# Forming the low parts of W1 on TensorE and ScalarE in a graph-attention and mixture-of-experts kernel on eight cores

## Chip, cores and metric

One Trainium2 chip, all eight cores, one launch. Each core takes 16 of the 128 graphs and every core holds all the weights. The metric is the device time in microseconds of the slowest core.

## What is computed

Per graph of 128 nodes with 128 features: a graph attention layer with a residual, then a mixture of 8 experts of which each node uses its best 2, with a residual.

```python
def _L0_gnn_ref(h, adj, W, a, gamma, beta):      # h = layernorm(x)
    Wh = jnp.matmul(h, W)
    s1 = einsum('bnf,f->bn', Wh, a1)             # a1, a2: halves of a
    s2 = einsum('bnf,f->bn', Wh, a2)
    e = leaky_relu(s1[:, :, None] + s2[:, None, :], 0.2)
    attention = softmax(where(adj > 0, e, NEG), axis=2)
    h_prime = jnp.matmul(attention, Wh)
    return gelu(layernorm(h_prime) * gamma + beta)

def _L0_ffn_ref(x, gamma, beta, Wr, br, W1, b1, W2, b2):
    xn = layernorm(x) * gamma + beta
    top_vals, top_idx = top_k(xn @ Wr + br, 2)   # 8 experts
    w_full = softmax(top_vals) spread over the 8 experts
    for e in range(8):
        y += (gelu(xn @ W1[e] + b1[e]) @ W2[e] + b2[e]) * w_full[..., e, None]

x = x + _L0_gnn_ref(layernorm(x), adj, ...)      # x: (128, 128, 128) f32
x = x + _L0_ffn_ref(layernorm(x), ...)           # W1: (8, 128, 256)
```

## The kernel before

The 16 graphs of a core go in five blocks of 2, 3, 4, 4 and 3 graphs (`BLOCKS`). Each block runs through named stages: `norm_stats`, `mask`, `normalise`, `node_scores`, `values`, `scores`, `softmax`, `probT`, `mix`, `project`, `affine` (the attention), then `ffn_stats`, `ffn_norm`, `logits`, `gates`, `gatesT`, `bias_term`, and for each of the 8 experts `up` (first product and gelu) and `down` (second product and gated sum). The dictionary `PROGRAM` holds, for each of TensorE, ScalarE, VectorE and GpSimd, the order of these stages written out word by word; `stage.block` or `up.block.expert`. Each engine works its list strictly in order, and semaphores join the lists. The first two blocks ("early") take `values` as a product of the normalised rows with `W_Wa`, which is W with two more columns, W times a.

The first product of an expert is done in three products of rounded operands (fp32r): W1 low part times xn high part (L822), W1 high times xn high (L823), W1 high times xn low (L828). The high part of W1 is a ScalarE copy that rounds (`split_W1_hi`, L467), in four parts of two experts; the low part is a VectorE subtraction (`split_low`, L284, stage `split_W1_lo`). Three PSUM banks take the first products, two take the second products. All other products (L790 second product, L875 values, L920 project, L932 logits) are plain f32, each of them two instructions in the trace; transposes (L832) are one.

W times a: TensorE spreads the row a over the partitions (`spread_a`, L844), VectorE multiplies with W and sums (stage `W_a`, L585 and L588), behind `norm_stats.1` in its list. `warm` (L839) is a product of the identity with itself into a bank that nothing reads; the list has six. TensorE's list begins with `spread_a.0`. `turn_rows` transposes the columns W a and the rows b1 for later use; ScalarE copies both out (L475, L477), and the first `up` waits for that.

The DMAs of x, adj, W1, b1, b2, the small FFN tensors and W2 are issued by SP in this order, then x and adj of blocks 2 to 4; those of W, a and the GNN's gamma and beta by ScalarE. The square roots are GpSimd powers (L365).

## Times and profile before

| | us |
|---|---|
| median of 3 runs | 151.57 (151.04 to 152.34) |
| the profiled execution, its own time | 151.06 |
| span of its slowest core, core 0 | 148.9 |
| spans of all cores | 146.4 to 148.9 |
| PE, DVE, ACT, POOL busy on core 0 | 134.3, 104.8, 79.9, 41.6 |
| mean granted TensorE clock, core 0 and core 1 | 0.954 and 0.965 |

The span goes from the first to the last instruction of a core. A granted clock of 1.0 stands for 2.4 GHz, 0.5 for 1.2 GHz.

### The profile page before, as it was taken

The page shows a single profiled execution, that of the slowest core. Times are in us where ns is not written, and L with a number is a line of the kernel's source. Part 1 is how long each engine was busy: PE and PEld are TensorE (multiplying, and loading weights), DVE is VectorE, ACT ScalarE, POOL GpSimd, SP SyncE. Part 2 cuts the span into 40 slices and gives each one's busy share as a digit, 9 for nine tenths or more (in the row PEclk, how much of TensorE's full clock was granted, in tenths as well). Part 3 has the DMA queues.
Part 4 walks back from the last instruction along what each step waited for, and adds up shares of the span by engine and source line. Part 5 has one row for each costly group of instructions (what it writes and reads, how often), then busy time and mean ns, then how long its engine had stood idle before and what let it go on. Part 6 is the DMA issues. An engine that isn't in the chain of part 4 may idle for free.

```text
span 148.9 us, 2930 instructions; the slowest of 8 cores (146.4 to 148.9 us)
## 1 busy us (share of the span) xinstructions
PE 134.3 (90%) x930; PEld 125.1 (84%) x930; DVE 104.8 (70%) x462; ACT 79.9 (54%) x159; POOL 41.6 (28%) x74
## 2 busy tenths in 40 slices
PE   0759357999999999999999999999999999999991
PEld 0548245999998999999899899999988999999991
DVE  0376998958998999998897684494866069516633
ACT  3024863376679472984941989461286522625050
POOL 5220123839235743332235303020340202000000
PEclk9999855589999999999999999999999999999999
DMA  3789970000000100000010000000200000100001
GB/s 88 156 246 211 260 208 0 0 0 4 2 0 7 37 0 0 4 0 0 2 53 4 0 0 0 7 0 2 70 0 0 4 0 0 51 24 0 0 0 53
DMA packets 8916, 5.57 MB, mean 37 GB/s; under 512 B 947, under 2 KB 8390, under 8 KB 8902
## 3 DMA queue, kind: packets, MB, share of 16 engines
q1 hardware_dynamic: 8752, 5.33, 13.5%
q8 instruction: 7, 0.11, 0.4%
q10 hardware_dynamic: 150, 0.07, 0.2%
q14 instruction: 7, 0.06, 0.1%
HBM read 4.34 MB, written 1.05 MB: 36 GB/s over the span
## 4 chain that ended last, share of the span: by engine, by line
PE 78%; DVE 9%; DMA 4%; issue 2%; ACT 2%; POOL 1%; SPq 1%; DVEq 0%; ACTq 0%
PE y_bank L790 36%; PE hid_bank L822 10%; PE hid_bank L823 10%; PE hid_bank L828 10%; DMA x_in<-x_dram 4%; PE bank_a L932 3%; DVE acc L562 2%; PE bank_b L920 2%; PE bank_b L832 2%; PE bank_a L832 2%; PE bank_c L907 1%; PE y_bank L875 1%; ACT L457 1%; PE bank_c L875 1%; PE y_bank L832 1%
## 5 line engine op out<-in xcount | busy, mean ns | idle before, releaser
L457 ACT ACTIVATE hid<-hid_bank,b_sb 128x384 f32<-128x384 f32 (+2 forms) x80 | 45.1, 602 | 34.9 <-PE hid_bank L828 32.8
L790 PE MATMUL y_bank<-W_sb,hid 128*128 128x128 f32 x504 | 60.6, 275 | 0.0
L790 PEld LDWEIGHTS y_bank<-W_sb,hid 128*128 128x128 f32 x504 | 59.0, 192 | 0.5
L562 DVE SCALAR_TENSOR_TENSOR acc<-y_bank,gate,acc 128x128 f32<-128x128 f32 x126 | 36.1, 344 | 19.3 <-PE y_bank L790 18.8
L822 PE MATMUL hid_bank<-xn_hi,W_lo 128*128 128x384 f32 (+2 forms) x80 | 30.7, 384 | 0.2 <-ACT hid L457 0.2
L823 PE MATMUL hid_bank<-xn_hi,W_hi 128*128 128x384 f32 (+2 forms) x80 | 28.8, 360 | 0.0
L828 PE MATMUL hid_bank<-xn_lo,W_hi 128*128 128x384 f32 (+2 forms) x80 | 27.9, 359 | 0.0
L822 PEld LDWEIGHTS hid_bank<-xn_hi,W_lo 128*128 128x128 f32 x80 | 16.1, 201 | 1.9 <-ACT hid L457 0.5
L828 PEld LDWEIGHTS hid_bank<-xn_lo,W_hi 128*128 128x128 f32 x80 | 15.9, 200 | 1.4
L823 PEld LDWEIGHTS hid_bank<-xn_hi,W_hi 128*128 128x128 f32 x80 | 16.1, 201 | 0.9
L428 POOL TENSOR_TENSOR xn_lo<-xn,xn_hi 128x384 fp32r<-128x384 f32 (+2 forms) x5 | 5.6, 1123 | 19.3 <-ACT xn L529 19.3
L434 POOL TENSOR_TENSOR top_exp<-e_base,top_gap 128x3 f32<-128x3 f32 (+2 forms) x5 | 4.4, 882 | 16.7 <-DVE top_gap L718 16.7
L764 DVE TENSOR_TENSOR acc<-bank_a,x 128x384 f32<-128x384 f32 (+2 forms) x5 | 2.9, 579 | 6.6 <-PE bank_a L946 6.6
L497 ACT ACTIVATE prob<-score,neg_max 128x128 f32<-128x128 f32 x16 | 6.2, 391 | 2.3 <-DVE neg_max L652 2.3
L395 POOL TENSOR_TENSOR x_Wa<-x_norm,Wa 128x512 f32<-128x512 f32 (+1 forms) x6 | 7.0, 1185 | 1.5 <-DVE x_norm L568 1.5
L413 POOL TENSOR_TENSOR x<-x_in,h_act 128x384 f32<-128x384 f32 (+1 forms) x4 | 4.6, 1146 | 8.4 <-ACT h_act L517 8.4
L568 DVE TENSOR_SCALAR y_norm<-x,mv_f,rstd_f 128x128 f32<-128x128 f32 x16 | 4.5, 343 | 3.3 <-POOL rstd_f L365 3.3
L545 DVE BATCH_NORM_STATS2 st_a<-x_in 128x6 f32<-128x128 f32 x16 | 3.6, 280 | 4.4 <-DMA x_in<-x_dram 4.4
L517 ACT ACTIVATE h_act<-h_affine 128x384 f32<-128x384 f32 (+2 forms) x5 | 2.7, 544 | 6.7 <-DVE h_affine L682 6.7
L404 POOL TENSOR_TENSOR scale_h<-mv_h,sum_eps 128x3 f32<-128x3 f32 (+2 forms) x5 | 1.0, 198 | 18.6 <-DVE mv_h L549 18.5
L568 DVE TENSOR_SCALAR x_norm<-x_in,mv_a,rstd_a 128x128 f32<-128x128 f32 x16 | 4.6, 342 | 1.6 <-POOL rstd_a L365 1.4
L527 ACT ACTIVATE xn_hi<-bank_a,ffn_beta_sb,ffn_gamma_sb 128x384 fp32r<-128x384 f32 (+2 forms) x5 | 3.4, 690 | 2.9 <-PE bank_a L832 2.9
(126 smaller groups left out, 172.4 us busy)
## 6 DMA issues: line engine op xcount, KB each, us to landing
W_sb<-L_ffn_W_dram SPq DMA_DIRECT2D x4, 256.0 KB, 7.3
x_in<-x_dram SPq DMA_DIRECT2D x2, 256.0 KB, 7.6
adj_in<-adj_dram SPq DMA_DIRECT2D x2, 256.0 KB, 6.3
out_dram<-acc SPq DMA_DIRECT2D x2, 256.0 KB, 2.3
x_in<-x_dram SPq DMA_DIRECT2D x2, 192.0 KB, 5.6
adj_in<-adj_dram SPq DMA_DIRECT2D x2, 192.0 KB, 5.4
out_dram<-acc SPq DMA_DIRECT2D x2, 192.0 KB, 2.0
x_in<-x_dram SPq DMA_DIRECT2D x1, 128.0 KB, 3.2
```

Of the source, the lines that this page charges most:

```text
L395: ins = g.tensor_tensor(x_Wa[q][:, r, 0:n, :], x_norm[q][:, 0:n, :], Wa[:, r:r + 1, :].to_broadcast([128, n, D]), ALU.mult)
L413: g.tensor_tensor(x1[q][:, 0:n, :], x_in[b][:, :, :], h_act[q][:, 0:n, :], ALU.add).then_inc(r_x1, 1)
L428: g.tensor_tensor(xn_lo[q][:, 0:n * N], xn[q][:, 0:n * N], xn_hi[q][:, 0:n * N].bitcast(F32), ALU.subtract).then_inc(f_lo, 1)
L457: a.activation(hid[e % NH][:, h, 0:tokens], hid_bank[m % NHB][:, 0:tokens], ACT.Gelu, bias=b1_sb[:, m:m + 1]).then_inc(act[m], 1)
L497: ins = a.activation(prob[q][:, j, :], score[q][:, j, :], ACT.Exp, bias=neg_max[q][:, j:j + 1], accum_out=prob_sum[q][:, j:j + 1])
L562: ins = v.scalar_tensor_tensor(acc[q][:, j, :], down_at(b, e, j), gate[q][:, j, e:e + 1], acc[q][:, j, :], ALU.mult, ALU.add)
L568: ins = v.tensor_scalar(dst[:, j, :], src[j], mv[:, j, 0:1], rstd[:, j:j + 1], ALU.subtract, ALU.mult)
L790: ins = t.matmul(down_at(b, e, j), hid[e % NH][:, h, cols], W2_sb[:, e * HH + h, :], start=(h == 0), stop=(h == HH - 1))
L822: t.matmul(dst, W1_lo[:, e, cols], xn_hi[q][:, 0:tokens], start=True, stop=False)
L823: t.matmul(dst, W1_hi[:, e, cols], xn_hi[q][:, 0:tokens], start=False, stop=False)
L828: t.matmul(dst, W1_hi[:, e, cols], xn_lo[q][:, 0:tokens], start=False, stop=True).then_inc(up[m], 1)
L832: ins = t.transpose(ap[:, j * 128:(j + 1) * 128], src[j], ident[:, :])
```

## The change

Five things are done:

- `split_W1_lo` leaves VectorE. TensorE's new stage `lift_W1` multiplies the identity with a part of W1 (128x512, f32) and adds minus the identity times the part's rounded high part (fp32r), into `bank_a`; ScalarE copies the bank with rounding into `W1_lo`. The first `ffn_norm` waits for all four, since it uses the same bank.
- W a: the row `a_row`, its spreading and VectorE's two instructions go. a is loaded as two columns of 128 values by two DMAs from ScalarE's queue; TensorE transposes W (`turn_W`), ScalarE copies it, TensorE multiplies (`W_a`), ScalarE copies the two columns.
- VectorE makes minus the identity at its start.
- 32 `warm` products in place of six: ten ahead of all else, the others strewn among the stages up to `logits.0`.
- All four orders are rewritten. For block 0, ScalarE now has three `split_W1_hi` and one `split_W1_lo` ahead of `softmax.0`, and VectorE has `normalise.1` and both masks ahead of `scores.0` and `norm_stats.2` ahead of `ffn_norm.0`. In the blocks behind, the same stages interleave in a different order.

```diff
 "PE": """
-  spread_a.0 spread_gnn.0 node_scores.0 warm.0 warm.0 values.0 warm.0 node_scores.1 scores.0 warm.0 values.1
-  scores.1 probT.0 project.0 probT.1 project.1 turn_rows.0 ffn_norm.0 warm.0 warm.0 logits.0 up.0.0 up.0.1
-  up.0.2 up.0.3 gatesT.0 down.0.0 down.0.1 bias_term.0 up.0.4 up.0.5 down.0.2 up.0.6 down.0.3 up.0.7 scores.2
-  ffn_norm.1 down.0.4 down.0.5 logits.1 up.1.0 down.0.6 probT.2 down.0.7 mix.2 up.1.1 up.1.2 gatesT.1
+  warm.0 warm.1 warm.2 warm.3 warm.4 warm.5 warm.6 warm.7 warm.8 warm.9 turn_W.0 W_a.0
+  node_scores.0 warm.10 warm.11 values.0 spread_gnn.0 warm.12 warm.13 scores.0 warm.14 node_scores.1 lift_W1.0
+  warm.15 values.1 scores.1 lift_W1.1 probT.0 warm.16 warm.17 warm.18 project.0 warm.19 lift_W1.2 warm.20
+  warm.21 probT.1 warm.22 warm.23 warm.24 warm.25 turn_rows.0 warm.26 lift_W1.3 warm.27 warm.28 project.1
+  ffn_norm.0 warm.29 warm.30 warm.31 logits.0 up.0.0 up.0.1 up.0.2 up.0.3 gatesT.0 down.0.0 bias_term.0 up.0.4
+  down.0.1 up.0.5 down.0.2 up.0.6 down.0.3 up.0.7 scores.2 ffn_norm.1 down.0.4 down.0.5 logits.1 up.1.0
...
-  bias_term.4 up.4.4 up.4.5 down.4.2 down.4.3 down.4.4 down.4.5 up.4.6 up.4.7 down.4.6 down.4.7
+  bias_term.4 up.4.2 up.4.3 down.4.0 down.4.1 up.4.4 up.4.5 down.4.2 up.4.6 up.4.7 down.4.3 down.4.4 down.4.5
+  down.4.6 down.4.7
 "ACT": """
-  node_scores.0 spread_gnn.0 split_W1_hi.0 values.0 node_scores.1 softmax.0 split_W1_hi.1 probT.0
-  split_W1_hi.2 values.1 softmax.1 affine.0 split_W1_hi.3 probT.1 turn_rows.0 ffn_norm.0 up.0.0 up.0.1 up.0.2
-  gatesT.0 up.0.3 affine.1 up.0.4 up.0.5 up.0.6 up.0.7 ffn_norm.1 softmax.2 probT.2 up.1.0 up.1.1 mix.2
+  turn_W.0 W_a.0 node_scores.0 values.0 spread_gnn.0 split_W1_hi.0 split_W1_hi.1 node_scores.1 split_W1_hi.2
+  split_W1_lo.0 softmax.0 split_W1_hi.3 probT.0 split_W1_lo.1 values.1 softmax.1 affine.0 split_W1_lo.2
+  probT.1 split_W1_lo.3 ffn_norm.0 turn_rows.0 up.0.0 up.0.1 up.0.2 up.0.3 gatesT.0 affine.1 up.0.4 up.0.5
 "DVE": """
-  norm_stats.0 normalise.0 norm_stats.1 W_a.0 mask.0 normalise.1 values.0 mask.1 scores.0 values.1
-  split_W1_lo.0 scores.1 probT.0 project.0 split_b2.0 probT.1 affine.0 split_W1_lo.1 ffn_stats.0 split_W1_lo.2
-  split_W1_lo.3 ffn_norm.0 norm_stats.2 mask.2 project.1 logits.0 gates.0 affine.1 normalise.2 bias_term.0
-  down.0.0 down.0.1 ffn_stats.1 down.0.2 node_scores.2 ffn_norm.1 down.0.3 scores.2 down.0.4 down.0.5
+  norm_stats.0 normalise.0 norm_stats.1 values.0 normalise.1 mask.0 mask.1 scores.0 values.1 split_b2.0
+  scores.1 probT.0 project.0 affine.0 ffn_stats.0 norm_stats.2 ffn_norm.0 mask.2 probT.1 project.1 logits.0
+  gates.0 affine.1 normalise.2 bias_term.0 down.0.0 ffn_stats.1 down.0.1 down.0.2 node_scores.2 ffn_norm.1
 "POOL": """
-  norm_stats.0 norm_stats.1 project.0 ffn_stats.0 ffn_norm.0 split_b2.0 logits.0 project.1 norm_stats.2
+  norm_stats.0 norm_stats.1 split_b2.0 project.0 ffn_stats.0 norm_stats.2 ffn_norm.0 logits.0 project.1
...
-            scalar.dma_start(a_row[:, :], gnn_a.rearrange("k o -> o k")).then_inc(a_loaded, 16)
+            for r in range(2):
+                scalar.dma_start(a_cols[:, r:r + 1], gnn_a[r * D:(r + 1) * D, :]).then_inc(a_loaded, 16)
...
+                if stage == "turn_W":
+                    scalar.wait_ge(W_turned, 1)
+                    a.copy(WT[:, :], hid_bank[1][:, 0:128]).then_inc(WT_copied, 1)
+                if stage == "W_a":
+                    scalar.wait_ge(Wa_product, 1)
+                    a.copy(Wa_cols, hid_bank[1][:, 128:130]).then_inc(Wa_ready, 1)
+                if stage == "split_W1_lo":
+                    scalar.wait_ge(W1_lifted, b + 1)
+                    a.copy(W1_lo[:, part_rows(b), :], one_bank(bank_a)).then_inc(W1_lo_ready, 1)
...
+            dve.wait_ge(ident_ready, 1)
+            v.tensor_scalar(neg_ident[:, :], ident[:, :], -1.0, None, ALU.mult).then_inc(neg_ready, 1)
...
-                    v.tensor_tensor(W_a[:, :, :], hid_bank[1][:, 0:2 * D].rearrange("p (r d) -> p r d", r=2),
-                                    W_sb.unsqueeze(1).to_broadcast([128, 2, D]), ALU.mult).then_inc(W_a_ready, 1)
-                    v.tensor_reduce(Wa_cols, W_a[:, :, :], AX_X, ALU.add).then_inc(Wa_ready, 1)
-                if stage == "split_W1_lo":
-                    split_low(v, dve, b)
...
+                if stage == "turn_W":
+                    pe.wait_ge(w_loaded, 16)
+                    t.transpose(hid_bank[1][:, 0:128], W_sb, ident[:, :]).then_inc(W_turned, 1)
+                if stage == "W_a":
+                    pe.wait_ge(WT_copied, 1)
+                    pe.wait_ge(a_loaded, 32)
+                    t.matmul(hid_bank[1][:, 128:130], WT[:, :], a_cols[:, :], start=True, stop=True).then_inc(Wa_product, 1)
+                if stage == "lift_W1":
+                    pe.wait_ge(W1_hi_ready, b + 1)
+                    pe.wait_ge(neg_ready, 1)
+                    need(pe, W1_lo_ready, b)
+                    t.matmul(one_bank(bank_a), ident[:, :], W1_sb[:, part_rows(b), :], start=True, stop=False)
+                    t.matmul(one_bank(bank_a), neg_ident[:, :], W1_hi[:, part_rows(b), :], start=False, stop=True
+                             ).then_inc(W1_lifted, 1)
...
                 if stage == "ffn_norm":
                     pe.wait_ge(f_norm, b + 1)
+                    if b == 0:
+                        pe.wait_ge(W1_lo_ready, W1_PARTS)
```

## Rows read from the trace of the kernel before

**Rows 1.** The page, 40 slices of 3.7 us: granted TensorE clock in tenths.
```profile
PEclk9999855589999999999999999999999999999999
```
**Rows 2.** Cores: span and mean granted clock of the core that ended first.
```profile
core 1: 146.4 us, clock 0.965
```
**Rows 3.** Core 0 by stretch: length, busy of each engine, PEclk, DMA share, GB/s.
```profile
26.60:31.10 4.50, 4.50 (x21) 4.49 (x22) 4.01 (x27) 2.44 (x6) 3.83 (x6) 0.50 0.00 0
44.00:144.60 100.60, 100.35 (x736) 94.97 (x736) 70.66 (x324) 56.87 (x102) 24.65 (x30) 1.00 0.03 10
```
**Rows 4.** Timeline of TensorE, core 0: start, length, line, operation; idle before, releaser.
```profile
9.83 1.21 PE L875 MATMUL bank_c<-W_Wa,x_normT 128*128 128x130 f32 x4 [1.74 <-DVE W_Wa L588]
...
25.75 1.02 PE L932 MATMUL bank_a<-Wr_sb,xn 128*128 128x8 f32 x4 [0.32 <-ACT xn L529]
26.62 0.56 PE L822 MATMUL hid_bank<-xn_hi,W_lo 128*128 128x256 f32 x1
...
31.71 1.95 PE L790 MATMUL y_bank<-W_sb,hid 128*128 128x128 f32 x16
33.42 0.37 PE L946 MATMUL bank_a<-b_parts,gateT 96*128 96x256 f32 x1
33.62 0.28 PE L822 MATMUL hid_bank<-xn_hi,W_lo 128*128 128x256 f32 x1
33.74 0.28 PE L823 MATMUL hid_bank<-xn_hi,W_hi 128*128 128x256 f32 x1
```
**Rows 5.** Timeline of VectorE, core 0.
```profile
7.89 0.68 DVE L545 BATCH_NORM_STATS2 st_a<-x_in 128x6 f32<-128x128 f32 x3 [1.39 <-DMA x_in<-x_dram]
...
10.18 0.86 DVE L568 TENSOR_SCALAR x_norm<-x_in,mv_a,rstd_a 128x128 f32<-128x128 f32 x3 [0.30 <-POOL rstd_a L365]
...
21.37 1.26 DVE L284 TENSOR_TENSOR W_lo<-W_sb,W_hi 128x512 fp32r<-128x512 f32 x2
23.23 0.60 DVE L568 TENSOR_SCALAR y_norm<-x,mv_f,rstd_f 128x128 f32<-128x128 f32 x2 [0.59 <-POOL rstd_f L365]
23.75 0.86 DVE L545 BATCH_NORM_STATS2 st_a<-x_in 128x6 f32<-128x128 f32 x4
...
27.11 0.17 DVE L707 TENSOR_TENSOR logits<-bank_a,br_sb 128x16 f32<-128x16 f32 x1
...
29.95 0.17 DVE L757 TENSOR_TENSOR gate_parts<-gate,gate_parts 128x16 f32<-128x16 f32 x1
```
**Rows 6.** Timeline of TensorE, core 1: the same product twice.
```profile
9.48 0.63 PE L839 MATMUL hid_bank<-ident 128*128 128x128 f32 x2
...
10.71 0.39 PE L839 MATMUL hid_bank<-ident 128*128 128x128 f32 x2
```
**Rows 7.** DMA issues, core 0: size, median us from issue to landing.
```profile
W_sb<-L_ffn_W_dram SPq DMA_DIRECT2D x4, 256.0 KB, 7.3
...
ffn_gamma_sb<-L_ffn_gamma_dram SPq DMA_DIRECT2D x1, 0.5 KB, 4.6
```
**Rows 8.** Timeline of ScalarE, core 0.
```profile
14.12 0.40 ACT L497 ACTIVATE prob<-score,neg_max 128x128 f32<-128x128 f32 x1 [1.50 <-DVE neg_max L652]
...
18.46 1.28 ACT L517 ACT_TABLE_LOAD   x1
...
28.07 1.33 ACT L457 ACTIVATE hid<-hid_bank,b_sb 128x256 f32<-128x256 f32 x3 [2.38 <-PE hid_bank L828]
...
44.62 0.59 ACT L507 COPY probT<-bank_b 128x512 f32<-128x512 f32 x1 [0.75 <-PE bank_b L832]
```
**Rows 9.** Timeline of GpSimd, core 0: two square roots (L365) and their preparation (L420).
```profile
5.13 0.72 POOL L365 TENSOR_TENSOR rstd_a<-rstd_a,half_power 128x2 f32<-128x2 f32 x1
...
21.55 0.54 POOL L420 TENSOR_SCALAR rstd_f<-mv_f 128x2 f32<-128x2 f32 x1 [2.59 <-DVE mv_f L549]
22.17 1.02 POOL L365 TENSOR_TENSOR rstd_f<-rstd_f,half_power 128x2 f32<-128x2 f32 x1
...
36.99 0.20 POOL L420 TENSOR_SCALAR rstd_f<-mv_f 128x3 f32<-128x3 f32 x1
```

More of the change, by code:

```diff
@@ L51 @@
-        ffn_norm.2 down.1.4 down.1.5 logits.2 down.1.6 probT.3 down.1.7 mix.3 up.2.0 project.3 up.2.1 gatesT.2
-        up.2.2 bias_term.2 down.2.0 down.2.1 down.2.2 up.2.3 up.2.4 up.2.5 up.2.6 scores.4 ffn_norm.3 down.2.3
-        up.2.7 down.2.4 logits.3 probT.4 down.2.5 mix.4 up.3.0 down.2.6 up.3.1 project.4 gatesT.3 down.2.7
-        bias_term.3 down.3.0 down.3.1 up.3.2 up.3.3 up.3.4 down.3.2 up.3.5 up.3.6 up.3.7 ffn_norm.4 down.3.3
-        down.3.4 down.3.5 logits.4 down.3.6 up.4.0 down.3.7 up.4.1 up.4.2 up.4.3 gatesT.4 down.4.0 down.4.1
@@ new lines @@
+        ffn_norm.0 warm.29 warm.30 warm.31 logits.0 up.0.0 up.0.1 up.0.2 up.0.3 gatesT.0 down.0.0 bias_term.0 up.0.4
+        down.0.1 up.0.5 down.0.2 up.0.6 down.0.3 up.0.7 scores.2 ffn_norm.1 down.0.4 down.0.5 logits.1 up.1.0
+        down.0.6 down.0.7 probT.2 up.1.1 down.1.0 mix.2 gatesT.1 up.1.2 bias_term.1 project.2 up.1.3 up.1.4 down.1.1
+        down.1.2 up.1.5 down.1.3 down.1.4 up.1.6 up.1.7 scores.3 ffn_norm.2 down.1.5 down.1.6 logits.2 down.1.7
+        probT.3 up.2.0 mix.3 up.2.1 gatesT.2 up.2.2 project.3 bias_term.2 up.2.3 down.2.0 up.2.4 down.2.1 scores.4
@@ L71 @@
-        down.0.0 down.0.1 ffn_stats.1 down.0.2 node_scores.2 ffn_norm.1 down.0.3 scores.2 down.0.4 down.0.5
-        norm_stats.3 mask.3 logits.1 gates.1 normalise.3 down.0.6 down.0.7 probT.2 project.2 bias_term.1 affine.2
-        down.1.0 node_scores.3 down.1.1 ffn_stats.2 down.1.2 down.1.3 ffn_norm.2 norm_stats.4 scores.3 down.1.4
-        normalise.4 down.1.5 down.1.6 logits.2 probT.3 gates.2 project.3 down.1.7 affine.3 bias_term.2 down.2.0
-        down.2.1 node_scores.4 down.2.2 ffn_stats.3 ffn_norm.3 mask.4 scores.4 down.2.3 down.2.4 down.2.5 logits.3
@@ new lines @@
+        gates.0 affine.1 normalise.2 bias_term.0 down.0.0 ffn_stats.1 down.0.1 down.0.2 node_scores.2 ffn_norm.1
+        down.0.3 scores.2 down.0.4 down.0.5 norm_stats.3 down.0.6 logits.1 gates.1 down.0.7 probT.2 mask.3
+        normalise.3 bias_term.1 down.1.0 project.2 affine.2 down.1.1 down.1.2 ffn_stats.2 down.1.3 node_scores.3
+        ffn_norm.2 down.1.4 scores.3 down.1.5 down.1.6 logits.2 gates.2 norm_stats.4 normalise.4 down.1.7 probT.3
+        project.3 bias_term.2 affine.3 node_scores.4 down.2.0 down.2.1 mask.4 ffn_stats.3 scores.4 ffn_norm.3
@@ L79 @@
+        down.2.2 down.2.3 down.2.4 probT.4 logits.3 gates.3 down.2.5 down.2.6 project.4 affine.4 ffn_stats.4
+        ffn_norm.4 bias_term.3 down.2.7 down.3.0 logits.4 down.3.1 down.3.2 down.3.3 down.3.4 down.3.5 gates.4
+        bias_term.4 down.3.6 down.3.7 down.4.0 down.4.1 down.4.2 down.4.3 down.4.4 down.4.5 down.4.6 down.4.7
     """,
     "POOL": """
-        norm_stats.0 norm_stats.1 project.0 ffn_stats.0 ffn_norm.0 split_b2.0 logits.0 project.1 norm_stats.2
-        affine.1 normalise.2 ffn_stats.1 ffn_norm.1 logits.1 norm_stats.3 normalise.3 project.2 affine.2 ffn_stats.2
@@ L83 @@
[L83 removed]
+        norm_stats.0 norm_stats.1 split_b2.0 project.0 ffn_stats.0 norm_stats.2 ffn_norm.0 logits.0 project.1
+        affine.1 normalise.2 ffn_stats.1 ffn_norm.1 norm_stats.3 logits.1 normalise.3 project.2 affine.2 ffn_stats.2
+        ffn_norm.2 logits.2 norm_stats.4 normalise.4 project.3 affine.3 ffn_stats.3 ffn_norm.3 logits.3 project.4
         affine.4 ffn_stats.4 ffn_norm.4 logits.4
```

50 lines of the change are left out of this document (19 added, 31 removed).

## The prediction

> **What bounds the kernel now.** I read the page's clock slices first [rows 1], then the cores [rows 2], then core 0, the slowest, by stretch [rows 3], and then each engine's timeline of its first 45 us. The span falls in two. From 44 to 144.6 TensorE is busy for 100.35 of 100.6 us [rows 3]: there is nothing to gain there but by fewer products, and the change takes none away. Behind 144.6 stand 4.3 us of last sums and the store, untouched. So the end is the time at which the products of block 0 begin, plus their work. Block 0's first product starts at 26.62 [rows 4], and up to there TensorE mostly waits for a chain through all engines. Second, the granted clock falls to 1.2 GHz at about 17 and is back at 2.4 GHz at about 31 [rows 1]: the first 4.5 us of dense products run at half speed, 21 of them at 0.214 us each [rows 3], where the same form later takes 33.74 - 33.62 = 0.12 [rows 4]. Core 1 has the higher mean clock, 0.965, and ends at 146.4 [rows 2], but it had also come earlier to its first product, so not all of the 2.5 us is clock.
>
> **The chain to the first product, core 0.** I follow the new lists with durations of before and ask at each stage which wait ends last.
>
> *W times a.* Before, `values.0` waited for VectorE's sum until 9.83 [rows 4], since that sum stood behind the statistics of x of block 1, which landed at 7.89 [rows 5]. Ten warming products come first now: two instructions each, 0.63 us for the pair at 1.2 GHz and 0.39 at 2.4 [rows 6]; less the shared fill the pace is about 0.43 or 0.22, so they end at 6.1 at the latest if they start at 1.6 (my reading of when the identity is ready). Transposing, copying and multiplying take about another 1.2, so `values.0` starts near 8.1, 1.7 earlier. This buys little: `scores.0` now stands behind `normalise.1` on VectorE, which waits for GpSimd's root and runs from 10.18 to 11.04 as before [rows 5], then two masks and 1.5 us of score work: maxima at 13.2. The two column DMAs bring 256 pieces of 4 bytes. A DMA of that shape landed 4.6 us after its issue [rows 7], thus near 6.5; up to about 8.5 it costs nothing, as `normalise.1` covers it. For the traffic beside x I take 0.2, from 0 to 0.5.
>
> *Softmax and project.* `softmax.0` now stands behind three high parts and one low part of W1 on ScalarE. The parts were issued by 4.8 and land in 7.3 [rows 7], so by about 12. `lift_W1` does not occur before. An f32 product of 128 columns is two instructions of 0.11 (16 of them fill 31.71 to 33.42 [rows 4]); with 512 columns that is 4 x 0.224 = 0.9, the fp32r one four times a 128-column share of 0.06, 0.2: 1.1 us at 2.4 GHz, 2.2 at 1.2 GHz. The first lift runs from 11.4 to 12.7, its ScalarE copy of 128x512 takes 0.59 [rows 8], and `softmax.0` starts at 13.35 instead of 14.12 [rows 8]. These 0.8 us are given back: the second lift stands ahead of `probT.0` and three warming products ahead of `project.0`, so project ends at 16.8, as before. Then `softmax.1` ends near 18.3 and the gelu table behind it, 1.28 us, was what block 0's gelu waited for before, from 18.46 [rows 8]: 0.1 to 0.2 us gained. VectorE has lost 0.68 us of W1 work in that place, which lay beside this table load and gives nothing.
>
> *Root and norm.* Here the change pays. While VectorE did two W1 parts (1.26 us at 21.37 [rows 5]), GpSimd's preparation took 0.54 and its root 1.02; without such company the same kinds took 0.20 and 0.72 [rows 9]. Without the W1 work the pair is 0.64 shorter. Now `norm_stats.2` lies in that place (0.86 [rows 5] and about 0.4 more), ending 22.4, which lets `y_norm` start at 22.4 instead of 23.23 [rows 5]: 0.8 earlier. If GpSimd is blocked by these statistics too, 0.5 of it goes. The last lift and its copy end at 22.4 and do not hold `ffn_norm.0`, the transposes of which begin at 23.05. That is a tight place: at 1.2 GHz the lifts end 2 to 4 us later.
>
> The Trainium skill, "SBUF — State Buffer", section "Who interferes with whom", says that a VectorE instruction with two SBUF inputs contends with a GpSimd instruction that reads SBUF; by that rule the 0.64 is a wait for W1's subtraction, and statistics with one input would not bring it back.
>
> *To the first product.* Transposes and logits (1.02 [rows 4]) at 2.4 GHz save about 0.7. In their wake `turn_rows.0` on ScalarE (0.5 us of copies) now stands behind `ffn_norm.0`, and the first product waits for it: start at 25.1 instead of 26.62, **1.5 earlier**.
>
> *The first four experts.* Before, 26.62 to 31.6. At full clock TensorE would need 24 x 0.12 = 2.9. ScalarE then binds: eight gelus of about 0.43 (1.33 for three [rows 8]) from 25.9 are done at 29.3. The gates' work on VectorE takes 27.11 to 30.12 before [rows 5], 3.0 us from the logits; now from 25.4, behind `project.1`, to 28.4. So `gatesT.0` starts near 28.4 instead of 31.6, `down.0.0` (0.9) follows, ScalarE's copy of the gates is at 29.5, and `bias_term.0` starts at 29.55. It started at 33.42 [rows 4], but with `down.0.1` ahead of it, 0.9: 32.5. So **3.0 earlier** here, 1.5 of it from the clock.
>
> *Behind it.* TensorE's work is the same to the end. Until `ffn_norm.1` it has 6.0 us; the chain of block 1 (gelu, GpSimd's x add, its 2.5 us of products, root, VectorE) ends by my count at 35.8, just in time. In the steady stretch only 0.25 us is idle, so new orders can only keep it or lose. ScalarE at 57 of 100 us and VectorE at 71 [rows 3] leave room, and I find no `up` or `down` whose bank or buffer is late. I take 0; up to 1.5 is my bound for stalls.
>
> **The sum.** 148.9 - 3.0 + 0.2 = 146.1 of span. Profiled: 151.06 against a span of 148.9, so 2.2 more: 148.3. The median of the runs shown is 0.5 above that execution: **148.8 us**, 1.8% faster. A measurement of this kernel tells about 1% from no change.
>
> **Rivals.**
>
> - *The clock falls again all the same.* Some six transposes, `project.1` and a dozen scattered warming products are all that TensorE has beside the lifts between 17 and 25. If it falls near 17 as before, lifts 2 and 3 take 2.2 each, the last copy is at 23.6, `project.1` ends at 25, transposes, logits and the first product at 27.5, 0.9 late; the dense products run at half speed as before. Span 149.8, time 152.5. For it: before, the fall came with products and transposes present. Against: the work there grows from 5 to about 8 us. Chance 0.14. The Trainium skill, "TensorE: Matmul & The Clock Gate", section "Part 4: PE-mode transpose", says that a transpose does not count as activity for the clock; by that rule the plain warming products and the lifts must hold it alone, and this rival gains.
> - *The slower side: cold through the head.* Lifts 0 and 1 stand in TensorE's queue ahead of `values.1` and `probT.0`. If the clock is low there, each costs 1.1 more, the warming products 0.2 each; I count `project.0` at 21.2 instead of 16.8, the first product near 30.1, 3.5 late. Time 155.1. It decides where the clock is not up by 11.4, when the first lift starts. Core 1 had it by 10.71 [rows 6] with less work ahead. The ten products from 1.6 on speak against. Chance 0.07.
> - *The new orders stall.* A late buffer in blocks 1 to 4 or block 1 not ready at 35.9: up to 1.5 of the 2.8 is lost, 149.5 to 151.2. Chance 0.13.
> - *More is gained*, since in the likeliest case I charged the tight places: 147 or under, 0.06.
>
> The likeliest keeps 0.60, with its own range of 147.4 to 149.8. The range of 147.0 to 152.0 holds it, the stalls and part of the first rival. Faster by over 1% (below 150.05): 0.60 + 0.06 and a third of the stalls, 0.70. Slower by over 1% (above 153.1): the cold head and a tail of the first rival, 0.10. The rest, 0.20, within.
>
> **What would show it.** Right: granted clock 1.0 in all slices behind the second; the first L822 at about 25 on the slowest core; the preparation and root of `rstd_f` at 0.2 and 0.7; gelus of block 0 back to back; `bias_term.0` near 29.6; TensorE without idle time behind 36. Wrong: clock slices at 5 between 17 and 31; pairs of `lift_W1` of 2 us with ScalarE waiting for them ahead of a softmax; TensorE waits with a releaser behind 44; `values.0` held by the columns of a.

## The result, and the profile after

| | before | after |
|---|---|---|
| median of the runs on the same chips, us | 151.68 (21 runs) | 151.18 (21 runs) |
| lowest and highest, us | 150.25, 152.87 | 147.59, 153.38 |
| ratio, 95% interval | | 0.984 [0.980, 0.988] |
| the profiled execution, us | 151.06 | 153.38 |
| spans of its cores, us | 146.4 to 148.9 | 143.5 to 151.3 |

A ratio here rests on the runs in which both dies had the same clock and length, 7 of 21 for this kernel, and six of the experiments below have one launch of 166 to 171 us with a low clock (down to 0.80) on the cores of one die, which counts in their medians but in no ratio and no count of core spans. But in this kernel the low clock of a core turned out to be the kernel's own doing, and the 7 runs are the seven shortest of the 21, so the two medians, 0.3% apart, belong beside the ratio. By the ratio the kernel is 1.6% faster; the other 14 launches took 149.87 to 153.38 us, where before took 150.25 to 152.87 in all. The profiled execution is the slowest of the 21.

The views were read in the order of before: the page, the cores, then TensorE's timeline, here on three cores instead of one. The page, which is that of core 1, has the granted clock in 40 slices of 3.8 us:

```profile
PEclk9975599999999999999999999999999999999999
```

The dip from 17 to 31 [rows 1] is gone, but on this core there is one from about 9 to 19. The cores of the same execution, span and mean granted clock:

```profile
core 0: 143.7 us, clock 1.000
core 1: 151.3 us, clock 0.966
...
core 4: 147.3 us, clock 1.000
```

Before, the eight lay within 2.5 us. Now they lie 7.8 us apart, though all run the same program on equal shares. Over all 21 runs, 168 core spans, the lowest is 143.3, the median 144.7, and 58 are over 146.9; 20 of the 21 runs have at least one such core, and the time is that of the slowest.

TensorE's timeline of **core 0** (start, length, line, operation; idle before, releaser):

```profile
1.57 4.35 PE L844 MATMUL hid_bank<-ident 128*128 128x128 f32 x20 [1.57 <-POOL ident L342]
...
10.22 1.02 PE L859 MATMUL bank_a<-W_sb,ident 128*128 128x512 f32 x2
10.68 0.79 PE L860 MATMUL bank_a<-W_hi,neg_ident 128*128 128x512 f32 x1
...
14.99 0.67 PE L937 MATMUL bank_b<-value,probT 128*128 128x128 f32 x4
...
23.78 0.36 PE L827 MATMUL hid_bank<-xn_hi,W_lo 128*128 128x256 f32 x1
...
27.26 0.27 PE L958 MATMUL bank_a<-ident,gate_parts 128*96 128x128 f32 x1
...
28.22 0.36 PE L965 MATMUL bank_a<-b_parts,gateT 96*128 96x256 f32 x1
```

The same on **core 1**, the slowest:

```profile
1.57 4.45 PE L844 MATMUL hid_bank<-ident 128*128 128x128 f32 x20 [1.57 <-POOL ident L342]
5.86 0.27 PE L848 MATMUL hid_bank<-ident,W_Wa 128*128 128x128 f32 x1
9.97 0.56 PE L853 MATMUL hid_bank<-a_cols,WT 128*128 128x2 f32 x2 [3.84 <-DMA a_cols<-L_gnn_a_dram]
...
16.36 1.92 PE L859 MATMUL bank_a<-W_sb,ident 128*128 128x512 f32 x2
...
31.39 0.36 PE L827 MATMUL hid_bank<-xn_hi,W_lo 128*128 128x256 f32 x1
```

And on **core 4**, in the middle:

```profile
1.58 4.63 PE L844 MATMUL hid_bank<-ident 128*128 128x128 f32 x20 [1.58 <-POOL ident L342]
6.00 0.42 PE L848 MATMUL hid_bank<-ident,W_Wa 128*128 128x128 f32 x1
...
13.20 1.48 PE L859 MATMUL bank_a<-W_sb,ident 128*128 128x512 f32 x2
...
27.23 0.36 PE L827 MATMUL hid_bank<-xn_hi,W_lo 128*128 128x256 f32 x1
```

The first product of block 0, at 26.62 before [rows 4], comes at 23.78, 31.39 or 27.23. Two instructions serve as thermometers. The identity half of the lift takes 1.02 at 2.4 GHz, 1.92 at 1.2 GHz, and 1.48 where the clock rises within it; the transpose of W behind the warming products takes 0.27 or 0.42. So the two late cores differ. **Core 4 was never warm**: its transpose takes 0.42, and the clock is up at about 13.7, twelve microseconds after the first product. **Core 1 was warm and lost it**: its transpose takes 0.27, as quick as can be, but then W times a stands at TensorE's head until 9.97 for the columns of a, and the products behind it are slow. The same core by stretch, columns as in rows 3:

```profile
8.00:10.00 2.00, 0.03 (x1) 0.06 (x1) 0.00 (x0) 0.00 (x0) 0.00 (x0) 0.78 0.92 256
10.00:12.00 2.00, 2.00 (x10) 2.00 (x11) 0.99 (x6) 0.53 (x2) 0.65 (x2) 0.50 0.76 243
```

TensorE stands idle, DMA engines are busy for 0.92, and the clock falls from 1.00 to 0.50. x of block 1 is as late on that core (VectorE's timeline):

```profile
10.15 0.68 DVE L560 BATCH_NORM_STATS2 st_a<-x_in 128x6 f32<-128x128 f32 x3 [3.67 <-DMA x_in<-x_dram]
```

The clock column tells the two kinds apart over all runs, since it shows a fall but not a late rise. Of the 49 spans from 146 to 148.5, 41 have a clock of 0.996 or more, like core 4. Of the 14 over 148.5, 11 have 0.966 to 0.977, a fall as on core 1; the other three have 1.000. The nine runs without such a long span took 147.59 to 150.13, the twelve with one 150.92 to 153.38.

On core 0 the head went as the prediction has it, and quicker. GpSimd's preparation and root, 0.54 and 1.02 before [rows 9], VectorE's `y_norm`, at 23.23 before [rows 5], and the eight gelus in a row, where three took 1.33 before [rows 8]:

```profile
20.04 0.19 POOL L420 TENSOR_SCALAR rstd_f<-mv_f 128x2 f32<-128x2 f32 x1 [2.45 <-DVE mv_f L564]
20.31 0.69 POOL L367 TENSOR_TENSOR rstd_f<-rstd_f,half_power 128x2 f32<-128x2 f32 x1
21.53 1.35 POOL L367 TENSOR_TENSOR rstd_a<-rstd_a,half_power 128x4 f32<-128x4 f32 x1
```
```profile
21.04 0.61 DVE L583 TENSOR_SCALAR y_norm<-x,mv_f,rstd_f 128x128 f32<-128x128 f32 x2
```
```profile
24.66 3.27 ACT L458 ACTIVATE hid<-hid_bank,b_sb 128x256 f32<-128x256 f32 x8 [1.06 <-PE hid_bank L833]
```

And the steady stretch, core 0 by stretch, columns as in rows 3: TensorE is busy for all of it.

```profile
36.00:138.00 102.00, 102.00 (x751) 96.91 (x750) 73.04 (x331) 59.74 (x112) 25.64 (x31) 1.00 0.03 10
```

### The profile page after: what moved, and what is told of

Its sections match the earlier page's. It is cut to its first block, busy times and chain, and to the rows that moved or that the text cites. A ratio compares the mean times of both kernels' runs of the same rounds, so it can differ in the third digit from the quotient of the medians.

```text
span 151.3 us, 3066 instructions; the slowest of 8 cores (143.5 to 151.3 us)
## 1 busy us (share of the span) xinstructions
PE 142.0 (94%) x995; PEld 131.6 (87%) x995; DVE 102.1 (67%) x457; ACT 81.5 (54%) x165; POOL 41.2 (27%) x74
## 4 chain that ended last, share of the span: by engine, by line
PE 89%; DMA 5%; DVE 1%; ACT 1%; ACTq 1%; issue 0%; DVEq 0%
PE y_bank L795 37%; PE hid_bank L827 10%; PE hid_bank L828 10%; PE hid_bank L833 10%; DMA a_cols<-L_gnn_a_dram 5%; PE hid_bank L844 4%; PE bank_a L859 3%; PE bank_b L937 2%; PE bank_b L837 2%; PE bank_a L951 2%; PE bank_c L924 2%; PE bank_a L837 1%; DVE acc L577 1%; PE y_bank L837 1%; PE hid_bank L870 1%; PE bank_a L860 1%
## 5 line engine op out<-in xcount | busy, mean ns | idle before, releaser
L828 PE MATMUL hid_bank<-xn_hi,W_hi 128*128 128x384 f32 (+2 forms) x80 | 27.8, 348 | 0.0
L833 PE MATMUL hid_bank<-xn_lo,W_hi 128*128 128x384 f32 (+2 forms) x80 | 27.1, 349 | 0.0
L827 PEld LDWEIGHTS hid_bank<-xn_hi,W_lo 128*128 128x128 f32 x80 | 15.1, 189 | 2.0 <-ACT hid L458 0.8
L833 PEld LDWEIGHTS hid_bank<-xn_lo,W_hi 128*128 128x128 f32 x80 | 14.9, 188 | 1.4
L828 PEld LDWEIGHTS hid_bank<-xn_hi,W_hi 128*128 128x128 f32 x80 | 15.2, 189 | 0.8
L844 PEld LDWEIGHTS hid_bank<-ident 128*128 128x128 f32 x64 | 11.7, 260 | 3.4 <-issue 1.6
L844 PE MATMUL hid_bank<-ident 128*128 128x128 f32 x64 | 12.8, 351 | 1.6 <-POOL ident L342 1.6
L687 DVE SCALAR_TENSOR_TENSOR h_affine<-h_gain,scale_h,gnn_sb 128x128 f32<-128x128 f32 x16 | 4.6, 345 | 1.0 <-POOL scale_h L367 1.0
```

The costliest lines, as they stand in the source:

```text
L827: t.matmul(dst, W1_lo[:, e, cols], xn_hi[q][:, 0:tokens], start=True, stop=False)
L828: t.matmul(dst, W1_hi[:, e, cols], xn_hi[q][:, 0:tokens], start=False, stop=False)
L833: t.matmul(dst, W1_hi[:, e, cols], xn_lo[q][:, 0:tokens], start=False, stop=True).then_inc(up[m], 1)
L844: t.matmul(hid_bank[NHB - 1][:, 0:128], ident[:, :], ident[:, :], start=True, stop=True)
```

## The experiments

Four theories stood after this, and the kernels were made to tell them apart. **Never warm**: on some cores ten warming products don't raise the clock. **Late columns** (D in the expectations): the wait for a makes late cores. **Little from the parts**: what quick cores gain is the clock alone, and the low parts, W a and the orders bring nothing. And it had to be shown what the **orders behind the head** are worth (the head is all that comes before the first product of block 0). None of the twelve kernels leaves a part of the computation out; a warming product writes to a bank that nobody reads.

### No warming products

```diff
 "PE": """
-  warm.0 ... warm.9 turn_W.0 W_a.0 node_scores.0 warm.10 warm.11 values.0 ...   (all 32 taken out)
+  turn_W.0 W_a.0 node_scores.0 values.0 ...
```

> The changed kernel without any of its 32 warming products; all else stays. Theory A (the gain is a clock that is up early and stays up): the lifts run at 1.2 GHz, 2.2 us each in place of 1.25, on all cores; the first L827-like product comes at 27 to 30 us instead of 23.8 on the best core, no core ends below 146, time 151 to 155 us. Theory B (the gain is VectorE's relief and the new orders, the clock comes by itself with the lifts' own work): the best cores stay at 144 to 145, time 149 to 150.

Measured: median 151.41 of 11 runs, ratio 1.001 [0.997, 1.004]. All the gain is gone, and so is the spread downward: no core of the runs is under 145.8. Core 0's first lift is at half speed again; its second, at 15.68, takes 1.02, so the clock comes there by itself, only late:

```profile
12.22 1.93 PE L865 MATMUL bank_a<-W_sb,ident 128*128 128x512 f32 x2
```

Without the warming products the lifts, W a and the new orders together are worth nothing.

### The ten ahead alone, after's other parts kept

```diff
-  node_scores.0 warm.10 warm.11 values.0 spread_gnn.0 warm.12 warm.13 scores.0 ...   (warm.10 to warm.31 taken out)
+  node_scores.0 values.0 spread_gnn.0 scores.0 ...
```

> The changed kernel with the ten warming products ahead, and none of the 22 strewn behind. Theory F: ten ahead give the same chance of an early rise; behind it the lifts and real products are 60 to 80 per cent of TensorE's time; if these hold the clock, the best cores come to 143.5 to 144 as before and nothing is lost; if they do not, clock slices of 5 to 8 appear between 17 and 30 and no core ends below 145.5, time 150.5 to 152.

Measured: median 151.46 of 10, ratio 0.998 [0.993, 1.002]. Clocks in the profiled execution are 0.954 to 0.988 and the page, that of core 4 (granted clock in 40 slices of 3.75 us), shows one dip from about 7 to 19 us and a second from 22 to 30:

```profile
PEclk9955598699999999999999999999999999999999
```

The strewn ones are as needed as those ahead. The lifts do not hold the clock alone: only 2 of 72 core spans have a clock of 0.996 or more. Those two are 143.0 and 142.8 us, under the lowest of the kernel after (143.3), which hints that the strewn products cost some tenths where the clock would hold without them.

### Before, with ten warming products ahead

```diff
 "PE": """
+  warm.0 warm.0 warm.0 warm.0 warm.0 warm.0 warm.0 warm.0 warm.0 warm.0
   spread_a.0 spread_gnn.0 node_scores.0 warm.0 warm.0 values.0 ...
```

> The kernel before with ten warming products ahead of its TensorE list, nothing else changed. Theory A: the clock is at 2.4 GHz from about 6 us on many cores, but between 13 and 25 there is as little TensorE work as before, so it falls near 17 and the dense products start at 1.2 GHz; only the early products gain, time 150.5 to 152, slices of clock at 5 again. Theory C (only the early rise matters, once up it stays): the slices stay at 9, spans fall by 2 us, time 149 to 149.8.

Measured: median 151.55 of 10, ratio 0.995 [0.991, 0.999]. The clock slices of the page, that of core 3 (3.7 us each):

```profile
PEclk9965955569999999999999999999999999999999
```

The clock falls where it fell before [rows 1], and on this core once more, between 7 and 15. Ten ahead of before's list buy 0.5%.

### The low parts back on VectorE, no lifts

```diff
-  if stage == "split_W1_lo": ... a.copy(W1_lo[:, part_rows(b), :], one_bank(bank_a))        # ScalarE
+  if stage == "split_W1_lo": ... v.tensor_tensor(W1_lo[...], W1_sb[...], W1_hi[...], ALU.subtract)   # VectorE
-  lift_W1.0 to lift_W1.3                                                                    # TensorE
```

> The changed kernel with the low parts of W1 by VectorE's subtraction again (one part behind values.1, one behind affine.0, two behind ffn_stats.0), no lifts on TensorE, no copies on ScalarE; warming products and all other orders as changed. Theory A with the clock staying up: TensorE's chain loses two lifts of 1.25 us ahead of values.1 and probT.0, VectorE gains 0.7 us ahead of scores.1 and 1.3 beside GpSimd's root (0.6 longer again): time within 0.7 us of the changed kernel, the lifts themselves buy next to nothing. Theory B (VectorE's relief is the gain): 1.5 to 2.5 us slower than the changed kernel, about that of before. If without the lifts TensorE's work is too thin, the clock falls between 17 and 25 and the time goes to 151 to 152 by that.

Measured: median 153.4 of 8, ratio 1.003 [0.997, 1.009]. GpSimd's preparation and root are slow again on core 3 (0.53 and 1.02). But this kernel lost the clock too, which falls between 26 and 33 on the slowest core (0.972 to 0.989 on the eight), most likely because the lifts were part of what kept TensorE busy. With two causes at once this run can price neither; both are taken up again below.

### a loaded as one row, its columns made by TensorE

```diff
-            for r in range(2):
-                scalar.dma_start(a_cols[:, r:r + 1], gnn_a[r * D:(r + 1) * D, :]).then_inc(a_loaded, 16)
+            scalar.dma_start(a_row[:, :], gnn_a.rearrange("k o -> o k")).then_inc(a_loaded, 16)
...
+                    for r in range(2):
+                        t.matmul(hid_bank[0][:, r:r + 1], a_row[:, r * D:(r + 1) * D], ones_row[:, 0:1], ...)
```

> The changed kernel with a loaded as one row of 1 KB by one DMA and turned into two columns by two one-row products and a ScalarE copy, in place of two DMAs of 128 pieces of 4 bytes. Theory D (the columns land late on some core of most runs, TensorE idles for up to 4 us at once behind its ten warming products, and the clock then comes late there): W_a ends near 7 on every core, no core ends above 148, time 148.5 to 149.5 in nearly all runs. Rival E (the late rise is a matter of where the ten products fall, not of a): some core still ends at 147.4 and others at 149 to 151 as often as before, median 150.5 to 151.3.

Measured: median 151.6 of 10 runs (148.56 to 151.69); no ratio is given, since it would rest on one run. The 80 spans fall into three levels: 40 cores at 143.9 to 145.4, 21 at 146.2 to 146.8, 19 at 149.4 to 149.6. Nine of ten runs hold a core of the third. TensorE's timelines of core 0 (144.2 us) and core 1 (149.6 us):

```profile
1.57 4.23 PE L845 MATMUL hid_bank<-ident 128*128 128x128 f32 x20 [1.57 <-POOL ident L343]
7.02 0.38 PE L858 MATMUL hid_bank<-a_cols,WT 128*128 128x2 f32 x2 [0.42 <-ACT WT L468]
10.72 1.02 PE L864 MATMUL bank_a<-W_sb,ident 128*128 128x512 f32 x2
...
24.28 0.36 PE L828 MATMUL hid_bank<-xn_hi,W_lo 128*128 128x256 f32 x1
```
```profile
1.57 4.64 PE L845 MATMUL hid_bank<-ident 128*128 128x128 f32 x20 [1.57 <-POOL ident L343]
7.98 0.58 PE L858 MATMUL hid_bank<-a_cols,WT 128*128 128x2 f32 x2 [0.42 <-ACT WT L468]
14.40 1.91 PE L864 MATMUL bank_a<-W_sb,ident 128*128 128x512 f32 x2
...
29.72 0.36 PE L828 MATMUL hid_bank<-xn_hi,W_lo 128*128 128x256 f32 x1
```

This is the cleanest pair of the study. No DMA holds TensorE on either core; W a waits 0.42 for the same copy on both. What differs is the clock: 0.38 against 0.58 for the same product, 1.02 against 1.91 for the lift, 5.4 us at the first product of block 0. x of block 1 also lands later on core 1 (8.32 against 5.96), but that is not the cause: core 7 has it at 5.83, and its first lift is as late and as slow (1.91 at 14.39, span 149.4). So "never warm" is a cause by itself, with no late data in it.

Of the late columns the run says two things. As the cause of all late cores they fall: without their two DMAs nine runs in ten take 151.5 us or more. As the cause of the one kind they stand: none of the 80 spans has a clock under 0.988, where after had 11 long ones at 0.966 to 0.977. The late cores that remain are longer than core 4 of after (149.5, not 147.3), as the clock comes up behind the first lift, at about 17 instead of 13.7. The middle level (0.988) is a third case: on core 5 the clock is up at 7.76 (the product with a takes 0.38) and falls within 10 to 11 us (0.65 there, 0.50 after), though TensorE is shown busy for all of 9 to 12.

### Six, then ten, more warming products ahead

```diff
 "PE": """
+  warm.0 warm.0 warm.0 warm.0 warm.0 warm.0
   warm.0 warm.1 warm.2 warm.3 warm.4 warm.5 warm.6 warm.7 warm.8 warm.9 turn_W.0 W_a.0
```

> The changed kernel with sixteen warming products ahead of its list in place of ten (38 in all). Theory F (the slowest core is one on which the clock did not rise behind the ten products, and the rest of the head at 1.2 GHz costs it 2.4 to 5.5 us): the sixteen run until 8.4 at the latest, the clock is up on every core then, each core pays 0.5 to 2 us more than the best ones pay now, all spans lie at 144 to 146.5 and the time is 147.5 to 149. Rival G (the late cores are set by DMA landing or by the order of the stages): spans as spread as with ten, up to 149 to 151, plus up to 2 us.

> Twenty warming products ahead. Theory F: the clock rises during them on every core, so the four more cost about 0.9 us at 2.4 GHz over sixteen, or little where x of block 1 is the later; spans 145 to 147, time 148.5 to 150, no core late. Rival G: 2 us above the sixteen and spans spread up to 151.

> The kernel with sixteen warming products ahead once more, for its interval. Theory F: 147.9 to 148.4 in nearly all runs, all cores at clock 1.0, ratio to the kernel before 0.977 to 0.983. If the first time was luck of the phase, runs at 149.5 to 151.5 turn up among them.

Measured: sixteen ahead, median 148.17 of 5, ratio 0.981 [0.974, 0.987]; the same again, 148.06 of 6, 0.982 [0.977, 0.987]. Twenty ahead, 149.01 of 5, 0.988 [0.980, 0.995]. In the second series with sixteen, 47 of 48 cores lie between 144.5 and 146.0, one at 147.5, and every clock is 1.000. Core 2 of it, and core 3 of the first series:

```profile
1.57 6.05 PE L854 MATMUL hid_bank<-ident 128*128 128x128 f32 x32 [1.57 <-POOL ident L352]
8.09 0.38 PE L863 MATMUL hid_bank<-a_cols,WT 128*128 128x2 f32 x2 [0.35 <-ACT WT L477]
11.79 1.02 PE L869 MATMUL bank_a<-W_sb,ident 128*128 128x512 f32 x2
...
25.35 0.37 PE L837 MATMUL hid_bank<-xn_hi,W_lo 128*128 128x256 f32 x1
```
```profile
24.65 0.36 PE L837 MATMUL hid_bank<-xn_hi,W_lo 128*128 128x256 f32 x1
```

This is the test of "never warm". The products ahead fill 6.05 us on this core, and 5.34 to 6.79 over the sixteen cores of the two traces, instead of 4.26 to 4.63 after; everything behind starts later than on core 0 of after (25.35 against 23.78 at the first product), the quick cores lose a microsecond (median 145.2, where a quarter of after's are at 144.0 or under), and the kernel gains 3 us on after's median, because almost no core stays behind: 2 of 80 spans are over 147, and no clock is under 0.999. One of those two, 147.5, makes a run of 149.56, so the runs of 149.5 to 151.5 that would speak for luck have not gone altogether, and no trace shows what held that core. Whether late columns do harm here the two traces don't show, as no core in them waits for the columns. Twenty go past the point: they cost their length on every core (145.7 to 147.0 in the profiled execution). By its medians sixteen ahead is the fastest of the three: 148.06 against 151.23 for before in the same series, and 151.18 for after. By the ratios it can't be told from after (0.982 and 0.984), since after's ratio leaves out the runs with late cores that sixteen ahead does away with.

### After's head, before's orders behind it

```diff
 "PE", "ACT": after's list up to logits.0 / turn_rows.0, then before's from up.0.0
 "DVE", "POOL": after's list up to affine.1, then before's from affine.1
```

> The changed kernel with the orders of the kernel before from up.0.0 on (TensorE, ScalarE) and from affine.1 on (VectorE, GpSimd); the head, the lifts and the warming products as changed. Theory (the rewritten orders behind the head do nothing, since TensorE is busy all the time in either): best cores at 143.5 to 144.5, spans by core as with the changed kernel, time within 0.5 us of it. Rival (the new orders carry part of the gain): best cores at 145 to 146, 1 to 2 us slower.

Measured: median 151.97 of 10, ratio 0.998 [0.994, 1.003]. The lower quartile of the core spans is 144.9 where after has 144.0. To set the head aside, I take a core with a quick head: on core 3 the first product of block 0 is at 24.04 and the last product of all at 141.25, 117.2 us; on core 0 of after 23.78 and 140.03, 116.25. Core 3 of this kernel, then core 0 of after:

```profile
24.04 0.36 PE L836 MATMUL hid_bank<-xn_hi,W_lo 128*128 128x256 f32 x1
...
43.04 0.44 PE L836 MATMUL hid_bank<-xn_hi,W_lo 128*128 128x384 f32 x1 [0.20 <-ACT hid L467]
...
141.25 0.61 PE L804 MATMUL bank_c<-W_sb,hid 128*128 128x128 f32 x4
```
```profile
140.03 0.61 PE L795 MATMUL bank_c<-W_sb,hid 128*128 128x128 f32 x4
```

After has no wait with a releaser there. All cores agree: from the first product of block 0 to the end of the span they take 120.8 to 121.0 us here, whatever their head was like, and 119.9 to 120.2 in after. So the new orders are worth 0.9 us. Of it 0.34 is idle time of TensorE between the two points (0.43 against 0.09), nearly all of it before 50, in the crossing from block 0 to block 1; where the rest lies is not shown.

### Sixteen ahead, low parts on VectorE, five warming products for each lift

```diff
-  lift_W1.0 ... lift_W1.3
+  warm.0 warm.0 warm.0 warm.0 warm.0   (in place of each)
   split_W1_lo on VectorE as above
```

> Sixteen warming products ahead, the low parts of W1 by VectorE's subtraction again (placed as in the run with the low parts on VectorE), and five warming products (1.1 us at 2.4 GHz) where each lift stood. TensorE's load is that of the changed kernel, its arithmetic for W1 is gone. Theory A (a lift is worth as much as any other filler for the clock; moving the subtraction off VectorE brings the 0.7 us beside GpSimd's root and some of the 0.6 us ahead of scores.1): clock 1.0 on nearly all cores, spans 0.7 to 1.5 us above those with sixteen ahead and lifts, 145.3 to 147.3, time 148.8 to 149.7. Rival B (the relief of VectorE is most of the gain): above 150.5. Rival H (the lifts cost as much as they bring): 148.2 as with sixteen ahead.

Measured: median 150.79 of 4, ratio 0.999 [0.993, 1.005], against 148.06 for the kernel with the lifts. On 19 of 32 cores the clock is under 0.999, down to 0.977, so the filler did not hold it quite as the lifts do, and 2.7 us is too high a price for the low parts alone. A matched pair gives a better one. Core 1 here (clock 1.0, span 146.0) and core 3 of the first series with sixteen ahead (144.6) have products ahead of the same length, 5.36 and 5.34 us; the first products of block 0 come at 26.04 and 24.65, 1.4 apart, and what is behind takes 120 us on both. On core 1 VectorE and GpSimd meet again as before:

```profile
20.92 1.26 DVE L607 TENSOR_TENSOR W_lo<-W_sb,W_hi 128x512 fp32r<-128x512 f32 x2
23.29 0.57 DVE L591 TENSOR_SCALAR y_norm<-x,mv_f,rstd_f 128x128 f32<-128x128 f32 x2
```
```profile
26.04 0.36 PE L840 MATMUL hid_bank<-xn_hi,W_lo 128*128 128x256 f32 x1
```
```profile
21.09 0.53 POOL L432 TENSOR_SCALAR rstd_f<-mv_f 128x2 f32<-128x2 f32 x1 [2.57 <-DVE mv_f L572]
21.71 1.02 POOL L379 TENSOR_TENSOR rstd_f<-rstd_f,half_power 128x2 f32<-128x2 f32 x1
```

Taking W1's subtraction off VectorE is thus worth 1.4 us, the 0.67 of root and preparation (1.55 against 0.88) among it. That price holds for the new orders only. They put `norm_stats.2` ahead of `y_norm` too, so that `y_norm` starts at 23.29 though the root has ended at 22.73; before's own order has these statistics behind it, and what that gives is in the next run.

The same trace shows what late data cost where the clock does not fall. On core 0 the columns of a come 1.19 us late and x of block 1 lands at 9.67:

```profile
9.22 0.35 PE L866 MATMUL hid_bank<-a_cols,WT 128*128 128x2 f32 x2 [1.19 <-DMA a_cols<-L_gnn_a_dram]
...
28.14 0.36 PE L840 MATMUL hid_bank<-xn_hi,W_lo 128*128 128x256 f32 x1
```

Its clock is 1.000, its span 148.2; core 6, with longer products ahead (6.69 against 6.35 us) and no such wait, has the first product at 27.36 and 147.3. On core 7, with a wait of 2.08, the span is 148.2 as well, where cores 1 to 3 with about the same products ahead are at 146.0 to 146.2. Sixteen products ahead kept the clock through these waits, but not the time.

### Before, with its clock held by 51 warming products

```diff
 "PE": """
+  warm.0 x16
   spread_a.0 spread_gnn.0 node_scores.0 (+1) ... scores.1 (+5) probT.0 (+3) project.0 (+8) probT.1 (+8)
   project.1 turn_rows.0 (+3) ffn_norm.0 (+1) ...        (+n: so many more warm.0 behind the stage)
```

> The kernel before, all its stages and orders as they were, with 51 warming products: sixteen ahead, the others in the places where TensorE waits up to logits.0. Theory A (the clock is the larger part of the gain): clock 1.0 on all cores, the transposes, logits and the first four experts at 2.4 GHz save 2.2 to 2.6 us, time 148.8 to 149.6. Rival B (VectorE's relief and orders are it): 150.5 to 151.5. If the filling is still too thin, the clock falls between 17 and 25 and the time stays at 151.

Measured: median 149.64 of 4, ratio 0.992 [0.986, 0.997]; clocks 0.997 and up. The root stays slow (0.54 and 1.02). Core 0:

```profile
24.87 0.36 PE L835 MATMUL hid_bank<-xn_hi,W_lo 128*128 128x256 f32 x1
...
29.09 0.31 PE L952 MATMUL bank_a<-ident,gate_parts 128*96 128x128 f32 x1 [0.59 <-DVE gate_parts L770]
```

The clock alone, net of what the products cost and with nothing else of the change, takes 151.23 to 149.64, 1.6 us. Sixteen ahead is another 1.6 us quicker, so the theory that the low parts, W a and the orders bring nothing falls: they bring about half, once the clock is there (with four and six runs the split is rough).

Where they bring it is another matter. Ahead of the first product they bring almost nothing: it comes at 24.02 to 26.30 on the eight cores here and at 24.65 to 26.10 in the two traces with sixteen ahead. Behind it the cores take 121.5 to 121.7 us to the end here, 120.8 to 121.0 with after's head and before's orders, and 119.9 to 120.2 with sixteen ahead. So 0.9 of the 1.6 are the orders behind the head, and 0.7 the gates of block 0: `gatesT.0` comes 4.2 us behind the first product here (29.09 on core 0) and 3.5 in after (27.26 and 23.78). The reason is likely the place of `norm_stats.2`, which VectorE, free of W1's subtraction, has done ahead of `y_norm`: it reads the logits 0.18 us behind the first product in after and 1.15 here. No run moves that stage alone.

### The warming products laid around W's transpose

```diff
-  (warm) x10 turn_W.0 W_a.0 node_scores.0 warm.10 warm.11 values.0
+  (warm) x7 turn_W.0 (warm) x6 W_a.0 node_scores.0 (warm) x3 values.0
```

> The changed kernel with sixteen warming products ahead of values.0, but with turn_W behind the seventh, W_a and node_scores.0 behind the thirteenth. Theory F: if all that is wanted is an unbroken early load, the clock comes up as with sixteen in one piece, and the chain to node_scores.0 is up to 1 us shorter: spans 144 to 146, time 147.3 to 148.1. Rival (transposes and the wait for a break the load): some cores late again at 147 to 149.5, time 149.5 to 151.5.

Measured: 147.52, 148.0, 149.62 and 152.94; median 148.81, ratio 0.983 [0.975, 0.991]. The fill costs less here, since it lies in the wait for the copy of W: 22 of 32 cores are at 143.9 to 145, and 147.52 is the lowest time of the study. But a pause is possible again. On core 3, 147.6 us:

```profile
4.93 1.84 PE L854 MATMUL hid_bank<-ident 128*128 128x128 f32 x12
8.86 0.39 PE L863 MATMUL hid_bank<-a_cols,WT 128*128 128x2 f32 x2 [2.08 <-DMA a_cols<-L_gnn_a_dram]
```

The clock rose within the twelve at 4.93 (0.15 each, where the fourteen ahead took 0.24 each) and fell around this wait: 0.82 over 4 to 12 us. x of block 1 is late there too, at 9.32. This is the late columns a second time: where TensorE waits for them, a core that had the clock can lose it. Another run has a core at 150.9 with 0.966, most likely the same, which no trace shows. With four runs the median can't be told from that of sixteen ahead; the run at 152.94 speaks against it.

## Why the prediction was right or wrong

By the ratio the direction and the size hold: 0.984 of 151.57 is 149.1 against the forecast of 148.8, inside its range of 147.0 to 152.0. By all 21 runs the time is 151.2, in the range too, but in its upper part, where the forecast had put "within 1%". That the figure came so near is in part luck: quick cores came out 2.4 us shorter than forecast (143.7 for 146.1), and late cores, which the sum did not hold, took 3.4 us and more back. The steps:

- **Cold through the head: missed.** I had given it 0.07, as something that befalls the kernel or doesn't. It befell single cores: 58 of 168 spans are over 146.9, and 20 of 21 runs have one. The condition was the right one ("decides where the clock is not up by 11.4"), and so was the mechanism: the lift at 1.92 ahead of `values.1`, the first product at 31.39 where I had written near 30.1. What failed is the evidence against it: "Core 1 had it by 10.71 ... with less work ahead. The ten products from 1.6 on speak against." That is one core of one execution. I worked out one core and took it for the kernel; the time is that of the slowest of eight, and what misses one core in three misses nearly every run. Its size was all or nothing too: most such cores rise at about 13.7 and pay 3.4 us at the first product (27.23 against 23.78), not the 5.0 of the forecast (30.1 for 25.1). And its "155.1" added the lateness to the old span, though behind the first product all ran at full clock in the new orders: core 1 has its first product 4.8 us later than core 0 of before, and ends only 2.4 later (151.3 for 148.9).
- **a's columns: missed.** "Up to about 8.5 it costs nothing ... I take 0.2, from 0 to 0.5." The issue-to-landing time of one small DMA was carried over to another without the traffic around it; on core 1 they landed at 9.97. The wait itself is 3.84, and the clock that falls in it I had not joined to it, though I named the sign ("`values.0` held by the columns of a"). With the fall of the clock it makes the slowest core of the trace; over the runs, 11 of the 14 spans over 148.5 us show such a fall.
- **The clock stays up from 17 to 31: right.** On the eight cores of the trace it stayed up from there, and the dense products run at 0.12 from the first. The rival that it falls again comes true where the fillers are taken out (the kernel with the ten alone, the one without lifts). The Trainium skill, "TensorE: Matmul & The Clock Gate", section "Part 4: PE-mode transpose", says that a transpose does not count as activity. Core 1 of the kernel with a as a row is in line with it: between 8 and 13 us TensorE is shown busy for 5.00 of 5.00, transposes among its work, and its products still run at half speed at 14.40. Which of the work there failed to count no run separates.
- **Root and norm: right, undersized.** 0.19 and 0.69 for 0.54 and 1.02, that is 0.68 shorter, against 0.64. The rule that I cited, "SBUF — State Buffer", section "Who interferes with whom" of the Trainium skill, fits: with the two-input subtraction beside it the pair is slow (before, before filled, and the two kernels with the low parts on VectorE), without it quick. The statistics with one input, beside the pair now (0.84 at 19.86), bring none of the wait back. `y_norm` started at 21.04, not 22.4. What I had put at nothing is what else a free VectorE gives: 1.4 us ahead of the first product in the new orders, in place of 0.64.
- **Softmax and project: the terms right, the start too late.** The lift takes 1.25 us at 2.4 GHz (10.22 to 11.47) against my 1.1, and 2.35 against 2.2 at half speed (core 1, 16.36 to 18.71). `softmax.0` began at 11.99 on core 0, not 13.35, since x of block 1 landed at 6.64 and `normalise.1` ran at 8.92; project ended at 15.66 and not at 16.8.
- **The first product: 25.1 predicted, 23.78, 27.23 or 31.39 found.** On a quick core 1.1 of the 1.3 too much was there at project. And the 26.62 that I measured the gain from is the latest core of before: the other seven had their first product at 24.35 to 25.91, so the gain ahead of it is 0.3 to 1.3 us for the quick cores of after (23.56 to 24.04), and next to nothing with sixteen ahead.
- **The first four experts: the time right, its cause in part wrong.** From the first product to `bias_term.0` 4.44 us (23.78 to 28.22) against 4.45 (25.1 to 29.55), the gelus back to back at 0.41. But "1.5 of it from the clock" is too much: from the first product to the end of the span the cores of before take 121.7 to 122.6 us, and filled, with the clock up, 121.5 to 121.7, about 0.5 less, as `gatesT.0` then waits for VectorE. The rest came from the orders.
- **Behind it: missed.** "New orders can only keep it or lose" was read off 0.25 us of idle time behind 44. The stretch from 31 to 44 was not read for it, and the new orders gave 0.9 us behind the head, of which 0.34 shows as idle time. In the rival that the orders stall, "149.5 to 151.2" does not follow from a loss of up to 1.5: that gives 150.3 at most.
- **Span to time, 2.2:** 2.1 (153.38 against 151.3).

So where the clock is up the change gives more than I said, spans of 143.5 to 144 for 146.1; where it is not, it gives it all back. With the clock up on every core, by six more products ahead, it is worth 151.23 to 148.06.
